# Probabilities times values: the eight products of a step go to the two output halves in turn

## The chip, the cores and the metric

The kernel runs on all eight cores of one Trainium2 chip; each core computes one half of the tokens of one of four batches, with no exchange between cores. The metric is the device time in microseconds (us) of the slowest core. Every time below is in us unless marked ns.

## The reference

A transformer layer on x of shape (4, 2048, 256), float32: a layer norm, then an attention branch and a mixture-of-experts branch, both added to x. The attention has 16 heads of 64 channels over 64 buckets of 32 tokens. Four heads are local (a bucket looks at itself and both neighbours), twelve are sorted (a bucket looks at itself and at a gated mixture of all buckets). Cut to what the change touches:

```python
local_out = jnp.einsum('bnij,bnje->bnie', attn, blv).reshape(b, lh, t, dh)
...
attn2 = jax.nn.softmax(dots2, axis=-1)
sink_out = jnp.einsum('buij,buje->buie', attn2, bv2).reshape(b, sh, t, dh)
out = jnp.concatenate([local_out, sink_out], axis=1)
out = out.transpose(0, 2, 1, 3).reshape(b, t, h * dh)
return out @ w_out + b_out
```

The second branch has 64 routed experts of 64 hidden units (top 8 of a softmax router) and two shared experts of 512.

## The kernel before

A core owns 1024 tokens, 32 buckets. Heads are worked in eight pairs p: pairs 0 and 1 are local, 2 to 7 sorted. One list, `SCHEDULE`, written out by hand in `schedule()`, holds all steps as tuples such as `("pv", p, k)`; each engine walks the same list and does its own part of each step, strictly in this order. A step of TensorE that fills a bank of PSUM takes the next of eight banks, waits that the bank's last user has been evicted (`wait_free`), and reports it full by a semaphore that the last instruction of the step increments (`full`).

The steps of a pair that matter here: `q` and `kv` (projections, three passes each, L556 to L558), `sorted` (the same for the mixed buckets, L556 to L558, evicted by L846 on ScalarE and L1008 on VectorE), `mix` (gate times tokens, L620, evicted by L875 on ScalarE and L1023 on VectorE), `s` (scores, L673 for sorted pairs, L660 and L663 for local ones), `v2` (values turned, L648), `max`, `exp`, `inv`, `mul` (softmax, on VectorE L1054, L1056, L1065, L1067, ScalarE L895, GpSimd L536), `pt` (probabilities turned, L681, evicted by L902 or L907 on ScalarE), `pv` (probabilities times values, L696), `op` (out projection) and `feat` (gate features, L720). While stage p projects and mixes pair p, the softmax, `pt`, `pv` and `op` of pair p - 1 are threaded between. Where a sorted pair precedes, `pv` 0 and `pv` 1 stand next to each other, `pv` 2 stands right before the next pair's `feat` (stages up to p = 6), `pv` 3 alone; for the local pairs all four stand apart; for pair 7, `pv` 0 and 1, then `pv` 2 and 3, stand together inside the start of the mixture of experts (steps `h`, `g`, `y`; L556 to L558, L941, L952, L1182, L1173, L1188, L541).

`outputs(p, k)` is the step `pv`. There are 8 x 4 = 32 of them, each with eight products: four pairs of buckets w = 4k + j by the two heads s. The product for head s goes to rows `half(s)` of the bank, partitions 0 to 63 or 64 to 127; its moving data are 64 columns of probabilities, its weights 64 columns of values over all 128 partitions. ScalarE (L913) and VectorE (L1072) evict the bank when the last of the eight is done.

The scores of a sorted pair (L673, line numbers of the loop L667 to L673) also write to the two halves, two products to one and two to the other in turn:

```python
for j in range(16):
    u = 16 * n + j
    jj = j // 2 % 2
    at = (j // 4 * 2 + j % 2) * 2 * W
    last = pe.matmul(outp[jj * DH:(jj + 1) * DH, at:at + 2 * W], qz[:, u].rearrange("p h q -> p (h q)"),
```

and so do the features, where `c` is innermost: two products to one half, two to the other (L720).

Of the kernel before, what the change touches and what calls it, by code (L numbers as in the profile page):

```python
# [187 lines left out]
def program(nc, a, out):  # L188
    with ExitStack() as ctx:
# [161 lines left out]
        def wait_evicted(eng, *step):  # L351

            eng.wait_ge(bank_free[PLAN.bank[step]], PLAN.fill[step])
# [4 lines left out]
        def psum(*step):  # L358
            return ps[:, PLAN.bank[step], :]
# [37 lines left out]
        def half(s):  # L397
            return slice(s * DH, (s + 1) * DH)
# [153 lines left out]
        def _(pe):  # L552
# [7 lines left out]
            def wait_free(*step):  # L560

                if PLAN.fill[step] > 1:
                    pe.wait_ge(bank_free[PLAN.bank[step]], PLAN.fill[step] - 1)

            def full(last, *step):
                last.then_inc(bank_full[PLAN.bank[step]], 1)
# [117 lines left out]
            def outputs(p, k):  # L684
                outp = psum("pv", p, k)
                wait_free("pv", p, k)
                wait_evicted(pe, "v2", p, k)
                wait_evicted(pe, "pt", p, k if p < LOCAL_PAIRS else k // 2)
                for s in range(2):
                    for j in range(4):  # L690
                        w = 4 * k + j
                        if p < LOCAL_PAIRS:
                            probs = pt[:, w * P:(w + 1) * P].rearrange("p (u h q) -> p h u q", u=2, h=2)[:, s]
                        else:
                            probs = ptz[:, w, :, s * W:(s + 1) * W]
                        last = pe.matmul(outp[half(s), j * 2 * W:(j + 1) * 2 * W], v2[:, w, half(1 - s)], probs, start=True, stop=True)  # L696
                full(last, "pv", p, k)
# [96 lines left out]
            def turn_outputs(t, r):  # L794
# [8 lines left out]
            pe.wait_ge(ident_in, 16)  # L803
            does = dict(
                warm=warm, xt=xt, kv=keys_values, q=queries, halo=halo, v2=v2_rows, s=scores, pt=turn_probs, pv=outputs, op=out_product,
                feat=features, logit=sort_logits, rt=turn_gate, mix=mix, sorted=sorted_kv,
                logits=logits, h=hidden, y=mixture, rows=turn_outputs,
# [482 lines left out]
```

## Time and profile before

| what | value |
|---|---|
| median of 3 runs | 532.73 us (532.52 to 533.09) |
| profiled execution, first to last instruction of its slowest core (core 4) | 530.8 us |
| the same for the other cores | 529.5 to 530.7 us |
| median of the runs over that span | 1.9 us |
| TensorE matmul busy | 507.0 us (96%), 3554 records |
| VectorE, ScalarE, GpSimd busy | 361.2, 284.3, 112.0 us |
| all L696 records | 512: 20.4 + 7.7 us busy |
| granted TensorE clock, mean | 0.988 on core 4, 0.988 to 0.993 on all |

The profiled execution was not timed apart from its span, so its own time is known by the span only; the runs that were timed lie 1.9 us above it. A float32 product of the program stands in the trace as two MATMUL records and two weight loads, so that a step `pv` of eight products is a group of 16 records. Records overlap: a record's own duration says little of what the next one waits, and the chain of work (each piece counted from the end of the one before) or the starts of the records say more.

### The profile page before, as it was taken

How to read it: one execution, taken by the hardware profiler on the slowest of the kernel's cores; microseconds unless marked ns; L12 is line 12 of the kernel's file. 1: busy time of each engine (PE TensorE's matmuls, PEld its weight loads, DVE VectorE, ACT ScalarE, POOL GpSimd, SP SyncE). 2: the span in 40 equal slices, each digit the busy share in tenths (PEclk: the TensorE clock that was granted, in tenths of full speed). 3: DMA queues.
4: the chain of work that ended last, by engine and by line, in shares of the span. 5: the costliest groups of instructions: out<-in, count | busy, mean ns of one | idle time of the engine just before them, and what ended most of it. 6: DMA issues, size and time to landing. Idle time of an engine off the chain costs nothing.

```text
span 530.8 us, 10988 instructions; the slowest of 8 cores (529.5 to 530.8 us)
## 1 busy us (share of the span) xinstructions
PE 507.0 (96%) x3554; PEld 432.9 (82%) x3554; DVE 361.2 (68%) x645; ACT 284.3 (54%) x512; POOL 112.0 (21%) x102
## 2 busy tenths in 40 slices
PE   4959989999999999999999999999999999999996
PEld 3857878988989999899899788888777777777774
DVE  4595677786776867857567232577777777777774
ACT  3616546456465574564667745554554554545552
POOL 4251315004031040030105202122112112122200
PEclk9969999999999999999999999999999999999999
DMA  8540060100101001200002001211111211211002
GB/s 221 150 80 0 11 77 2 46 2 1 47 2 47 2 1 46 82 1 1 1 4 80 18 23 41 59 41 40 61 40 41 60 41 40 60 41 41 0 2 79
DMA packets 14374, 21.66 MB, mean 41 GB/s; under 512 B 2800, under 2 KB 8048, under 8 KB 14320
## 3 DMA queue, kind: packets, MB, share of 16 engines
q1 hardware_dynamic: 14032, 20.38, 14.7%
q10 hardware_dynamic: 288, 0.59, 0.6%
q8 instruction: 31, 0.51, 0.4%
q14 instruction: 23, 0.19, 0.1%
HBM read 17.82 MB, written 1.05 MB: 36 GB/s over the span
## 4 chain that ended last, share of the span: by engine, by line
PE 62%; DVE 20%; issue 8%; ACT 7%; DMA 2%; DVEq 1%; ACTq 0%; POOL 0%; SPq 0%; POOLq 0%
PE ps L556 13%; PE ps L558 12%; PE ps L557 12%; PE ps L620 8%; DVE shared L1182 7%; PE ps L696 5%; DVE shared L1173 4%; ACT shared L941 2%; ACT mixed_h L932 2%; PE ps L648 2%; PE ps L673 2%; DVE wl L1188 2%; DMA xb<-in_x 2%; PE ps L681 1%; DVE pr L1056 1%
## 5 line engine op out<-in xcount | busy, mean ns | idle before, releaser
L952 ACT ACTIVATE wh<-shared 128x512 fp32r<-128x512 f32 x80 | 50.6, 633 | 96.5 <-DVE shared L1182 87.2
L1188 DVE TENSOR_TENSOR wl<-shared,wh 128x512 fp32r<-128x512 f32 x80 | 54.7, 684 | 61.8 <-ACT wh L952 61.8
L541 POOL TENSOR_TENSOR mixed_l<-work,mixed_h 128x512 fp32r<-128x512 f32 x40 | 51.9, 1300 | 187.9 <-ACT mixed_h L932 187.9
L1182 DVE TENSOR_TENSOR shared<-shared 128x512 f32<-128x512 f32 x64 | 60.3, 942 | 14.8 <-ACT shared L941 14.6
L556 PE MATMUL ps<-wh,mixed_h 128*128 128x512 f32 x160 | 64.5, 403 | 1.7 <-DVE wl L1188 1.5
L556 PE MATMUL ps<-xh,mixed_h 128*128 128x512 f32 x160 | 62.8, 393 | 0.0
L558 PE MATMUL ps<-wh,mixed_l 128*128 128x512 f32 x160 | 62.5, 391 | 0.0
L557 PE MATMUL ps<-wl,mixed_h 128*128 128x512 f32 x160 | 62.4, 390 | 0.0
L558 PE MATMUL ps<-xh,mixed_l 128*128 128x512 f32 x160 | 62.3, 390 | 0.0
L557 PE MATMUL ps<-xl,mixed_h 128*128 128x512 f32 x160 | 62.3, 389 | 0.0
L846 ACT ACTIVATE kv<-ps 64x256 f32<-64x256 f32 (+1 forms) x72 | 39.6, 621 | 38.9 <-PE ps L558 38.7
L941 ACT ACTIVATE shared<-ps,consts 128x512 f32<-128x512 f32 x80 | 54.0, 674 | 11.6 <-PE ps L558 10.2
L536 POOL TENSOR_TENSOR pr<-pr,rinv 128x512 f32<-128x512 f32 x20 | 20.8, 1042 | 181.3 <-DVE rinv L1067 181.3
L1008 DVE COPY kv<-ps 64x256 f32<-64x256 f32 (+1 forms) x72 | 44.8, 638 | 16.0 <-ACT kv L846 10.7
L620 PE MATMUL ps<-rt,rows_x 128*128 128x128 f32 x384 | 52.2, 286 | 0.0
L1023 DVE TENSOR_TENSOR mixed_l<-ps,mixed_h 128x512 fp32r<-128x512 f32 x48 | 32.4, 687 | 28.0 <-ACT mixed_h L875 27.9
L620 PEld LDWEIGHTS ps<-rt,rows_x 128*128 128x128 f32 x384 | 47.7, 196 | 1.2
L556 PEld LDWEIGHTS ps<-wh,mixed_h 128*128 128x128 f32 x160 | 30.0, 187 | 17.4 <-issue 12.1
L1173 DVE STREAM_SHUFFLE shared<-cwq 128x1024 f32<-128x1024 f32 x32 | 42.2, 1318 | 0.0
L556 PE MATMUL ps<-xh,wh 128*128 128x512 f32 x96 | 38.9, 405 | 0.0
L558 PE MATMUL ps<-xh,wl 128*128 128x512 f32 x96 | 37.6, 391 | 0.0
L557 PE MATMUL ps<-xl,wh 128*128 128x512 f32 x96 | 37.5, 390 | 0.0
(152 smaller groups left out, 1003.2 us busy)
## 6 DMA issues: line engine op xcount, KB each, us to landing
work<-in_block_w SPq DMA_DIRECT2D x40, 256.0 KB, 2.6
wst<-in_pair_w SPq DMA_DIRECT2D x7, 512.0 KB, 3.9
others<-in_x SPq DMA_DIRECT2D x2, 512.0 KB, 13.1
rows_x<-shared SPq DMA_DIRECT2D x8, 128.0 KB
rows_x<-others SPq DMA_DIRECT2D x8, 128.0 KB
out<-acc SPq DMA_DIRECT2D x4, 256.0 KB, 2.5
consts<-in_consts SPq DMA_DIRECT2D x1, 566.0 KB, 10.4
xb<-in_x SPq DMA_DIRECT2D x2, 256.0 KB, 5.7
```

Source lines behind the costliest of these rows:

```text
L541: nc.gpsimd.tensor_tensor(ffn_l[:, k % SLOTS, :], stage[:, k % SLOTS, :], ffn_h[:, k % SLOTS, :].bitcast(F32), ALU.subtract).then_inc(bloc ...
L556: pe.matmul(outp, ah, bh, start=start, stop=False)
L557: pe.matmul(outp, ah, bl, start=False, stop=False)
L558: return pe.matmul(outp, al, bh, start=False, stop=stop)
L620: last = pe.matmul(psum("mix", p, g, c)[:, j * P:(j + 1) * P], rows_x[:, GROUP * g + j, c::DC], rt[:].rearrange("p s r u -> p (s r u)"), s ...
L846: last = nc.scalar.activation(to, src, ACT.Copy)
L941: nc.scalar.activation(hid[:, n % 2, :], psum("h", k, t), ACT.Silu, bias=bias[:, k:k + 1]).then_inc(*free_of(("h", k, t)))
L952: nc.scalar.activation(gh[:, n % 2, :], hid[:, n % 2, :], ACT.Copy).then_inc(g_hi, 1)
L1008: last = nc.vector.tensor_copy(to, src)
L1173: nc.vector.stream_shuffle(cwb[:, r % 2, :], cwq[:], [r] * (E // 2)).then_inc(cwb_ready, 1)
L1182: nc.vector.tensor_tensor(src, src, cwb[:, r % 2, t * FT:(t + 1) * FT], ALU.mult).then_inc(hid_scaled, 1)
L1188: nc.vector.tensor_tensor(gw[:, n % 2, :], hid[:, n % 2, :], gh[:, n % 2, :].bitcast(F32), ALU.subtract).then_inc(g_ready, 1)
```

## The change

In `outputs(p, k)` the loop over the bucket pairs j becomes the outer one and the loop over the heads s the inner one. The same eight products with the same operands and the same places of output are issued; the order in which they go to the halves was 0 0 0 0 1 1 1 1 and is now 0 1 0 1 0 1 0 1. The last product, whose end reports the bank full, is (s = 1, j = 3) in both.

```diff
                 wait_evicted(pe, "pt", p, k if p < LOCAL_PAIRS else k // 2)
-                for s in range(2):
-                    for j in range(4):
-                        w = 4 * k + j
+                for j in range(4):
+                    w = 4 * k + j
+                    for s in range(2):
                         if p < LOCAL_PAIRS:
```

The order of instructions by engine, which names line, operation and tile but not the output half, is the same before and after on all five engines. On TensorE, in stage p = 3, the place where `pv` 0 and 1 of pair 2 stand together (`ps` is PSUM, `ptz` and `v2` the turned probabilities and values, `pr` the probabilities, `rows_x` the tokens, `rt` the gates; L681 is `pt`, L620 `mix`, L556 the start of `sorted`):

```order
L681 MATMUL ps<-consts,pr 128x128 x4
L620 MATMUL ps<-rt,rows_x 128x128 x4
L681 MATMUL ps<-consts,pr 128x128 x4
L620 MATMUL ps<-rt,rows_x 128x128 x4
L696 MATMUL ps<-ptz,v 64x64 x16
L620 MATMUL ps<-rt,rows_x 128x128 x8
L556 MATMUL ps<-mixed_h,wh 128x256
```

Nothing moves in or out of the row of 16 products; only their order within each eight is new. The same on TensorE where `pv` 2 stands before the features of the next pair (L720), a little later in the same stage:

```order
L557 MATMUL ps<-mixed_l,wh 128x256
L558 MATMUL ps<-mixed_h,wl 128x256
L696 MATMUL ps<-ptz,v 64x64 x8
L720 MATMUL ps<-xs,wst 64x32 x8
L620 MATMUL ps<-rt,rows_x 128x128 x8
L729 MATMUL ps<-sw,feat 32x128 x2
```

Here too the rows stand as before, with the eight products of L696 in the new order.

## Rows read from the trace of the kernel before

**Rows 1.** The page, parts 1 and 2: busy time; busy tenths and clock in 40 slices.

```profile
PE 507.0 (96%) x3554; PEld 432.9 (82%) x3554; DVE 361.2 (68%) x645; ACT 284.3 (54%) x512; POOL 112.0 (21%) x102
...
PEclk9969999999999999999999999999999999999999
```

**Rows 2.** Waits of TensorE, 50 to 310 us: total, times, longest.

```profile
PE ps L648 <- DVE work L1121: 1.0, 1, 1.0
PE ps L696 <- DVE kv L1008: 0.9, 1, 0.9
PE ps L681 <- DVEq L1060: 0.8, 1, 0.8
PE ps L681 <- POOL pr L536: 0.6, 2, 0.4
```

**Rows 3.** Line L696: duration ns min/median/max, first and last start.

```profile
L696 PE MATMUL ps<-ptz,v x384: 222/222/271, 123.6 to 306.2; 128*64 128x64 f32 x192
...
L696 PE MATMUL ps<-xb,v x128: 222/222/271, 54.8 to 98.4; 128*64 128x64 f32 x128
```

**Rows 4.** Chain of waits, 56 to 64 us: start, time, what.

```profile
56.31 0.90 PE ps L696 x16
...
58.79 0.61 PE ps L720 x16
...
60.30 0.90 PE ps L696 x16
```

**Rows 5.** Chain of waits, 144 to 149 us: scores of pair 3.

```profile
144.94 1.13 PE ps L673 x32
```

**Rows 6.** Chain of waits, 190 to 202 us: stage p = 5.

```profile
194.39 1.47 PE ps L696 x32
...
199.37 0.72 PE ps L696 x13
...
200.26 0.44 PE ps L720 x13
200.70 1.38 PE ps L620 x10
```

**Rows 7.** Timeline of TensorE, 199.25 to 200.7 us: start, us, instructions merged.

```profile
199.30 0.79 PE L696 MATMUL ps<-ptz,v 128*64 128x64 f32 x13
199.87 0.24 PE L720 MATMUL ps<-xs,wst 128*64 128x32 f32 x1
199.92 0.22 PE L696 MATMUL ps<-ptz,v 128*64 128x64 f32 x1
199.95 0.22 PE L720 MATMUL ps<-xs,wst 128*64 128x32 f32 x1
199.98 0.22 PE L696 MATMUL ps<-ptz,v 128*64 128x64 f32 x1
```

**Rows 8.** Timeline, 194.3 to 197.8 us: ScalarE, VectorE, TensorE, start of `sorted`.

```profile
196.56 0.69 DVE L1023 TENSOR_TENSOR mixed_l<-ps,mixed_h 128x512 fp32r<-128x512 f32 x1 [1.01 <-ACT mixed_h L875]
...
197.70 0.36 PE L556 MATMUL ps<-mixed_h,wh 128*128 128x256 f32 x1
```

**Rows 9.** Timeline, 250 to 252 us: VectorE's eviction and the scores behind it.

```profile
250.32 0.63 DVE L1008 COPY kv<-ps 64x256 f32<-64x256 f32 x1 [0.26 <-ACT kv L846]
...
251.09 1.09 PE L673 MATMUL ps<-kv,qz 128*64 128x64 f32 x29
```

**Rows 10.** Timeline, 61 to 69 us: ScalarE, GpSimd, VectorE after `pv` 0 of pair 0.

```profile
61.29 0.38 ACT L913 ACTIVATE aoh<-ps 128x256 fp32r<-128x256 f32 x1 [1.76 <-PE ps L696]
61.69 1.28 ACT L822 ACT_TABLE_LOAD   x1
...
66.20 1.82 POOL L519 TENSOR_TENSOR wl<-wst,wh 128x768 fp32r<-128x768 f32 x1
...
66.53 1.64 DVE L1099 TENSOR_TENSOR gl<-gl,gmax 32x128 f32<-32x128 f32 x1
```

**Rows 11.** Timeline, 338 to 380 us: VectorE's last product and TensorE behind it.

```profile
340.39 0.69 DVE L1188 TENSOR_TENSOR wl<-shared,wh 128x512 fp32r<-128x512 f32 x1 [2.03 <-ACT wh L952]
...
343.47 0.39 PE L556 MATMUL ps<-wh,mixed_h 128*128 128x512 f32 x1
...
378.33 0.66 DVE L1188 TENSOR_TENSOR wl<-shared,wh 128x512 fp32r<-128x512 f32 x1
...
379.14 0.47 PE L556 MATMUL ps<-wh,mixed_h 128*128 128x512 f32 x1
```

## Prediction

> **What bounds the kernel now.** I read the page first: TensorE is busy 96% of the span at full granted clock, the 2.4 GHz level, in all slices but the first [rows 1]. Then TensorE's waits between 50 and 310 us, where all 32 `pv` steps lie. The four largest entries make 3.3 us of 260 [rows 2], so TensorE's own stream sets the pace there, except for a stretch from about 66 to 87 us and one from 108 to 122 us in which VectorE's gate, router and softmax work is last. Then the products themselves: 384 + 128 = 512 records of L696, median 222 ns each [rows 3], far more than what one adds, since they overlap. So I took the chain of waits for their price: a lone `pv` costs 0.90 us for its 16 records [rows 4], two together 1.47 us for 32 [rows 6].
>
> **Why the order within a step can matter.** Two other steps have the same shape of weights (64 columns over 128 rows) but change the half more often. The features take 0.61 us for 16 records [rows 4], the scores 1.13 us for 32 [rows 5]; per record 35 to 38 ns, against 56 ns for a lone `pv`. The features' moving data are 32 columns, not 64, but the scores' are 64 as in `pv`. Also, 32 records of `pv` cost less than twice 16: 1.47 against 1.80 us. And where features follow a `pv`, L720 starts at 199.87, before L696 records of 199.92 and 199.98 that stand ahead of it in program order [rows 7]. I read this so: each half takes its records one after another, some 56 ns apart, and the two halves run side by side, but TensorE looks only a few instructions ahead. In half-by-half order the second half idles while most of the first four products run; its head start on the next step is what makes the pair cheaper. In alternating order both always have something.
>
> The Trainium skill, page "TensorE: Matmul & The Clock Gate", Part 3, The mechanism, says that a weight load overlaps matmuls in flight only when the row group differs. Both halves here use all 128 rows, so by that rule nothing would overlap better and the change would be worth 0, not the sum below. The scores, with the same rows, ran 32 records in 1.13 us [rows 5], which I take to decide against it.
>
> **The change part by part.** Nothing is added or removed; waits, banks, increments and all other engines' orders stay. Only the time from a step's first to its last product changes.
>
> - Lone steps: pair 0 has 4, pair 1 has 3, pairs 2 to 5 have 1 each, pair 6 has 2: 13. Each goes from 0.90 to 0.61 us, the nearest row with 16 alternating records [rows 4]: 0.29 us each, 3.77 us. Bounds: nothing, if 64 columns do not overlap as 32 do, and 0.34, if a lone step costs half of the scores' 1.13.
> - Steps followed by features: 5 (pairs 1 to 5). Now the two overlap already: from 199.37 to 200.70 is 1.33 us for 32 records [rows 6]. After, 32 records that alternate throughout cost 1.13 [rows 5]: 0.20 each, 1.0 us. Bounds 0 and 0.29.
> - Double steps: 7 (pairs 2 to 6 once, pair 7 twice). 1.47 [rows 6] to 1.13 [rows 5]: 0.34 each, 2.38 us. Bounds 0 and 0.40: records in turn two and two fit the short look-ahead better than the scores' four and four.
>
> Sum on TensorE: 3.77 + 1.0 + 2.38 = 7.15 us.
>
> What takes some of it back is who is late next.
>
> - Behind a double step in stages p = 4 to 7 stands the first `sorted`. It starts at 197.70 and waits for VectorE's L1023, which ends at 196.56 + 0.69 = 197.25 [rows 8]. That eviction hangs on ScalarE's series of `pt` and `mix` evictions, which starts at the end of `q`, before the double step. From an eviction's end to TensorE's start takes at least 0.14 where it binds: 250.32 + 0.63 = 250.95, start 251.09 [rows 9]. So `sorted` can come forward 197.70 - 197.25 - 0.14 = 0.31 and not 0.34. Four times 0.03: 0.1 us lost.
> - In pair 0 the gate's L1099 takes 1.64 us and ends at 68.17, just after GpSimd's L519 ends at 68.02. The latter hangs, through the table load and square root at 61.69 and the norm of the last tokens, on ScalarE's L913 at 61.29, which waits for the third `pv` [rows 10]. After L1099 VectorE is last until about 87 us. So the first three steps' gain of 0.87 passes through and the fourth's 0.29 is lost.
> - The second stretch of VectorE work, from 108 us, starts behind an eviction of `sorted` that TensorE feeds, so it moves forward as a whole. The scores behind L1008, where TensorE waits at the minimum [rows 9], are the same: L1008 waited for ScalarE, which waited for TensorE. Cost 0, and if VectorE's backlog there stood instead, see the first rival.
> - In the mixture of experts TensorE first has plenty ahead of it: L1188 ends at 341.08, its reader starts at 343.47. By 379 the gap is at the minimum: 378.99 to 379.14 [rows 11]. ScalarE and VectorE set the pace there. But VectorE was idle 2.03 us before the L1188 of 340.39, waiting for ScalarE and through it for TensorE, so their series starts when TensorE lets it, and moves forward with it. Cost 0.
>
> Net: 7.15 - 0.1 - 0.29 = 6.76 us. The profiled span of 530.8 becomes 524.0; the timed median lies 1.9 above that span, so 532.73 - 6.76 = **526.0 us**.
>
> **The rivals.** A fifth of a percent, 1.1 us, is about what a measurement of this kernel can tell from no change.
>
> 1. *Another engine's series keeps the place.* If the waits on VectorE's L1008 and on the gate chain are set by VectorE's own backlog, then the gain of all `pv` 3 (6 x 0.29 = 1.74), of the steps before features (1.0) and of pair 0 altogether (0.87) is lost: 6.76 - 3.61 = 3.15, giving 529.6 us. For it: VectorE is 68% busy [rows 1] and the gap is minimal at several scores. Against: it was idle 0.26 right before the L1008 at 250.32, waiting for ScalarE [rows 9].
> 2. *No more overlap than now.* The 64 columns of alternating products, or the weights, serialize; each step costs what it does. Change 0, 532.7 us. The skill's rule named above would give this; the scores' row speaks against it. That the new order is not what reaches the engine belongs here too; the instruction rows cannot show halves.
> 3. *A change of half has a price, slower.* A record has 222 ns at the median and 271 at most [rows 3]. If every change of half restarted a stream at 0.05 us, and the halves did not overlap, each step would have seven changes in place of one: 32 x 6 = 192 more, 9.6 us, 542.3 us. With the overlap gained it decides from 6.76 / 192 = 0.035 us per change. Against: the scores have seven changes in each 16 products and cost 35 ns per record in all.
>
> **How the numbers follow.** Forecast case 0.82: 6.76, with per-step bounds (0.40 for doubles adds 0.1 to 0.4; lone steps at 0.34 add 0.6) giving 525.0, and 527.3 if every step saves a fifth less than the rows it is priced by. Rival 1, wholly or in part: 0.10, 527.3 to 530.5. Rival 2: 0.04. Rival 3: 0.03. Other small outcomes under 1.1 us: 0.01. The range of 8 in 10 runs from 524.9 to 528.8, taking in part of rival 1. Faster 0.92, same 0.05, slower 0.03.
>
> **What would show it.** In the profile after, the chain should have L696 x16 at about 0.61 us and x32 at 1.07 to 1.13; a `pv` with features at 1.13; and each stage of sorted pairs shorter by some 0.8 us. The first `sorted` of stages 4 to 7 should sit 0.14 to 0.15 behind L1023's end. L1099 near 66 us should still end with GpSimd's L519. From 373 us the same pace as now, 6.8 us earlier. If L696 x16 stays at 0.90, rival 2 holds; if it shrinks and the span doesn't follow, rival 1; if it grows, rival 3.

## The result and the profile after

The changed kernel took 525.84 us (median of 5, 525.54 to 541.75), the one before 532.68 on the same chip: a ratio of 0.9876, 95% interval 0.9863 to 0.989, so 6.8 us or 1.2% faster. The run at 541.75 was disturbed and plays no part in the ratio, and such runs are left out of every median below.

The slowest core of the profiled execution has a span of 523.9 us. To compare like with like I stay with core 4, which the rows of before are from; its span is 523.8, against 530.8.

First the chain of waits of the changed kernel, core 4, pieces from three stretches (56 to 64, 141 to 147 and 185 to 199 us; start, time, what), for [rows 4], [rows 5] and [rows 6]:

```profile
57.43 0.61 PE ps L720 x16
58.95 0.61 PE ps L696 x16
...
141.35 1.13 PE ps L673 x32
...
189.98 1.08 PE ps L696 x32
...
194.66 0.62 PE ps L696 x16
195.27 0.49 PE ps L720 x16
195.76 2.08 PE ps L620 x16
```

A lone `pv` (16 records) now costs what the features cost, 0.61 us instead of 0.90. Two together cost 1.08 instead of 1.47, less than the scores' 1.13, which did not change. A `pv` with features costs 0.62 + 0.49 = 1.11 instead of 1.33, and L720 no longer stands mixed among the last records of L696.

The timeline of the changed kernel's core 4, VectorE and TensorE between 190 and 193.3 us, for [rows 8]:

```profile
192.16 0.69 DVE L1023 TENSOR_TENSOR mixed_l<-ps,mixed_h 128x512 fp32r<-128x512 f32 x1 [1.01 <-ACT mixed_h L875]
...
193.00 0.36 PE L556 MATMUL ps<-mixed_h,wh 128*128 128x256 f32 x1
```

The eviction ends at 192.85 and `sorted` starts 0.15 us later, where it stood 0.45 us behind before: it waits at the minimum now. And the timeline near 64 us, VectorE and GpSimd, for [rows 10]:

```profile
64.62 1.91 DVE L1099 TENSOR_TENSOR gl<-gl,gmax 32x128 f32<-32x128 f32 x1
...
64.58 1.81 POOL L519 TENSOR_TENSOR wl<-wst,wh 128x768 fp32r<-128x768 f32 x1
```

L1099 comes earlier relative to L519 than it did and takes 1.91 us instead of 1.64, ending 0.14 us behind L519 (66.53 against 66.39) just as before (68.17 against 68.02). TensorE's waits between 50 and 310 us, for [rows 2]:

```profile
PE ps L648 <- DVE work L1121: 1.3, 1, 1.3
PE ps L696 <- DVE kv L1008: 0.9, 1, 0.9
PE ps L681 <- DVEq L1060: 0.8, 1, 0.8
PE ps L681 <- POOL pr L536: 0.6, 2, 0.4
```

The first has grown from 1.0 to 1.3; the three others are the same. Last, the mixture of experts, the same L1188 and its reader on TensorE as the second pair of [rows 11]:

```profile
370.65 0.67 DVE L1188 TENSOR_TENSOR wl<-shared,wh 128x512 fp32r<-128x512 f32 x1
...
371.46 0.47 PE L556 MATMUL ps<-wh,mixed_h 128*128 128x512 f32 x1
```

The gap is at the minimum, 0.14 us, as before; the stretch has kept its pace and only starts earlier.

**A measure that resolves 0.1 us.** The start-up before about 50 us differs by up to 1.7 us between executions of the same core. So I compare the distance on core 4 from the start of the L681 group near 52 us to the start of the last L800 group. The timelines of the kernel before and after give:

```profile
52.94 0.30 PE L681 MATMUL ps<-consts,pr 128*128 128x128 f32 x1 [0.78 <-DVEq L1060]
...
525.88 1.06 PE L800 MATMUL ps<-consts,xb 128*128 128x128 f32 x8 [0.69 <-ACT xb L959]
```

```profile
52.16 0.63 PE L681 MATMUL ps<-consts,pr 128*128 128x128 f32 x4 [0.77 <-DVEq L1060]
...
518.20 1.06 PE L800 MATMUL ps<-consts,xb 128*128 128x128 f32 x8 [0.69 <-ACT xb L959]
```

That is 472.94 and 466.04 us: 6.90 us less. The other seven cores have 472.89 to 473.02 before and 466.06 to 466.20 after, and gain 6.76 to 6.96 each, so a difference below about 0.1 us is not read from this one core. The product at 379.14 before and 371.46 after stands at 326.20 and 319.30 from the same start, also 6.90 apart. The table has this distance on core 4 for every kernel; times are medians, "(one)" is a single run, and the last column is the time of the kernel before on the same chip.

| kernel | distance, us | against before | time, us | before, us |
|---|---|---|---|---|
| before | 472.94 | | 532.68 | |
| changed | 466.04 | -6.90 | 525.84 | 532.68 |
| e1, two and two | 466.88 | -6.06 | 526.4 | 532.86 |
| e2, three and three, then one and one | 469.36 | -3.58 | 529.8 (one) | 532.86 |
| e3, fourth step of pair 0 alone | 472.94 | 0.00 | 533.6 (one) | 532.86 |
| e4, scores in turn too | 465.66 | -7.28 | 525.75 | 532.86 |
| e5, third step and features ahead | 465.43 | -7.51 | 525.09 | 532.97 |
| e6, pair 2's weights split early | 464.57 | -8.37 | 524.70 | 532.97 |
| e7, e4 to e6 together | 463.37 | -9.57 | 524.45 | 533.88 |
| e8, before, with the split of e6 | 471.62 | -1.32 | 533.1 (one) | 533.88 |
| e9, all in one half | 480.08 | +7.14 | 542.0 (one) | 533.88 |

### The profile page after: what moved, and what is told of

It is laid out like the page before. It is cut to its first block, busy times and chain, and to the rows that moved or that the text cites. A ratio compares the mean times of both kernels' runs of the same rounds, so it can differ in the third digit from the quotient of the medians.

```text
span 523.9 us, 10988 instructions; the slowest of 8 cores (520.7 to 523.9 us)
## 1 busy us (share of the span) xinstructions
PE 500.4 (96%) x3554; PEld 426.2 (81%) x3554; DVE 360.6 (69%) x645; ACT 283.5 (54%) x512; POOL 112.0 (21%) x102
## 4 chain that ended last, share of the span: by engine, by line
PE 60%; DVE 21%; issue 8%; ACT 7%; DMA 1%; DVEq 1%; ACTq 0%; POOL 0%; SPq 0%; POOLq 0%
PE ps L556 13%; PE ps L558 12%; PE ps L557 12%; PE ps L620 9%; DVE shared L1182 8%; DVE shared L1173 4%; PE ps L696 4%; ACT shared L941 2%; ACT mixed_h L932 2%; PE ps L648 2%; PE ps L673 2%; DVE wl L1188 2%; DMA xb<-in_x 1%; PE ps L681 1%; DVE pr L1056 1%
## 5 line engine op out<-in xcount | busy, mean ns | idle before, releaser
L1188 DVE TENSOR_TENSOR wl<-shared,wh 128x512 fp32r<-128x512 f32 x80 | 54.6, 683 | 61.4 <-ACT wh L952 61.4
L556 PE MATMUL ps<-wh,mixed_h 128*128 128x512 f32 x160 | 64.5, 403 | 1.8 <-DVE wl L1188 1.5
L556 PE MATMUL ps<-xh,mixed_h 128*128 128x512 f32 x160 | 62.8, 392 | 0.0
L620 PE MATMUL ps<-rt,rows_x 128*128 128x128 f32 x384 | 52.2, 286 | 0.0
L1023 DVE TENSOR_TENSOR mixed_l<-ps,mixed_h 128x512 fp32r<-128x512 f32 x48 | 32.1, 685 | 24.6 <-ACT mixed_h L875 24.6
L620 PEld LDWEIGHTS ps<-rt,rows_x 128*128 128x128 f32 x384 | 47.7, 196 | 1.2
L556 PEld LDWEIGHTS ps<-wh,mixed_h 128*128 128x128 f32 x160 | 30.0, 187 | 17.6 <-issue 12.2
L556 PE MATMUL ps<-xh,wh 128*128 128x512 f32 x96 | 39.2, 408 | 0.0
```

Of the source, the lines that this page charges most:

```text
L556: pe.matmul(outp, ah, bh, start=start, stop=False)
L620: last = pe.matmul(psum("mix", p, g, c)[:, j * P:(j + 1) * P], rows_x[:, GROUP * g + j, c::DC], rt[:].rearrange("p s r u -> p (s r u)"), s ...
L1188: nc.vector.tensor_tensor(gw[:, n % 2, :], hid[:, n % 2, :], gh[:, n % 2, :].bitcast(F32), ALU.subtract).then_inc(g_ready, 1)
```

## The experiments

The theory: the two output halves are two streams that run side by side, each taking a record every 58 ns; TensorE looks only a few records ahead, so long runs to one half starve the other. The starts of the single records lie behind it (the trace does not name the half). In the `pv` step at 56.24 us of the kernel before they come at 0, 106, 165, 223, 281, 287, 340, 394, 398, 452, 456 and 510 ns, and then one by one, 58 to 59 ns apart, to 744: one stream, then two, then one. In the changed kernel they come in pairs 6 to 7 ns apart, a pair every 58 ns, and end at 464. Rivals: the number of changes of half matters by itself; or nothing overlaps and it is something else.

**e1: two and two.** In the changed kernel's `outputs`:

```diff
-                for j in range(4):
+                for s, j in ((0, 0), (0, 1), (1, 0), (1, 1), (0, 2), (0, 3), (1, 2), (1, 3)):
                     w = 4 * k + j
-                    for s in range(2):
...
```

The lines left out stand one level further out and are otherwise the same.

> The eight products of each step go to the halves as 0 0 1 1 0 0 1 1, as the scores do. Theory (each half takes a record every 58 ns, TensorE looks four records ahead of the oldest that has not started): a lone step's first to last start stays near 0.46 us, so the chain shows L696 x16 at 0.61 to 0.62 us and x32 at 1.08 to 1.13, like the changed kernel; time within 0.5 us of it, about 526. Rival (a step's time falls evenly with the number of changes of half: one change 0.90, seven 0.62): three changes give 0.80 us a lone step and the whole kernel gains 2.3 of the 6.8 us, about 530.4.

Measured, chain of waits, core 4 (the product stands on L695 in e1 and e2):

```profile
56.08 0.66 PE ps L695 x16
...
122.08 1.13 PE ps L695 x32
```

The double step is as the theory said, and the same as the scores; the lone one is 0.66 us, 0.05 above it. The rival's 0.80 is far off: going from one change of half to three, of the seven in the changed kernel, brings not a third of the gain but 88% of it (6.06 of 6.90). The time, a median of 526.4 and a ratio of 0.9873 (0.9852 to 0.9894), agrees. The theory's 0.61 for the lone step is missed too: a run of two products, four records, loses 0.05 us, once a step and once in a double step. In the starts the second stream has, besides the long first gap that every stream has (106 ns), one more gap of 99 ns in place of 58; the runs do not show why.

**e2: three and three, then one and one.** The same edit with the order (0, 0), (0, 1), (0, 2), (1, 0), (1, 1), (1, 2), (0, 3), (1, 3): three changes of half again, but longer runs.

> Order of halves 0 0 0 1 1 1 0 1. It has three changes of half like the order 0 0 1 1 0 0 1 1, but runs of three products, six records. Theory (look-ahead of four records): half 1 cannot start before the third record of half 0 starts, at 0.16 us, first to last start 0.62 us, so L696 x16 takes 0.77 us in the chain and x32 some 1.23. Rival (number of changes decides): the same as the order two and two, 0.80 or whatever that shows. With a look-ahead of six records it would be 0.61, with three 0.83.

```profile
55.88 0.78 PE ps L695 x16
...
122.55 1.25 PE ps L695 x32
```

0.78 and 1.25, expected 0.77 and 1.23. With the same number of changes as e1 it costs 0.12 us more a step, so the number does not decide; the length of the runs does. In the starts, the first record of the second half begins at 170 ns, 5 ns behind the third record of the first half (165); before, with runs of eight records, it begins at 287, 6 ns behind the fifth (281). Both times it is the record four places ahead in the order that has just started.

**e9: all eight in one half.**

```diff
-                        last = pe.matmul(outp[half(s), j * 2 * W:(j + 1) * 2 * W], v2[:, w, half(1 - s)], probs, start=True, stop=True)
+                        last = pe.matmul(outp[half(0), j * 2 * W:(j + 1) * 2 * W], v2[:, w, half(1 - s)], probs, start=True, stop=True)
```

> The changed kernel with all eight products of a pv step written to output half 0, so the second head's attention output is left out. Theory (one half takes a record every 58 ns, the two halves side by side): first to last start 0.106 + 14 x 0.058 = 0.92 us, L696 x16 at 1.07 us in the chain and x32 at 2.00, longer than half by half (0.90, 1.47). Rival (what differs between orders is the number of changes of half, at 0.05 us less per change, and there is no overlap of halves): with no change at all 0.94 us, and twice that for two.

```profile
55.49 1.07 PE ps L696 x16
...
124.02 2.01 PE ps L696 x32
```

The serial price, as the theory had it (1.07 and 2.00). With no second half, the steps cost more than half by half (0.90, 1.47), so even the order before had some overlap. One half's stream takes 2.01 - 1.07 = 0.94 us for 16 more records, 59 ns each; alternating, 32 records take 1.08, and 16 more cost 1.08 - 0.61 = 0.47, or 29 ns: two streams. In e9 the products of the two heads also go to the same place, one over the other; that is not what spaces the records, as those of the kernel before that go to different places of one half start the same 58 ns apart.

**e3: the fourth step of pair 0 alone.** Only `("pv", 0, 3)` alternates, 31 steps go half by half. In the changed kernel's `outputs` (the lines below again one level further out):

```diff
-                for j in range(4):
+                for s, j in (((m % 2, m // 2) if (p, k) == (0, 3) else (m // 4, m % 4)) for m in range(8)):
                     w = 4 * k + j
-                    for s in range(2):
...
```

> Only the fourth step pv of pair 0 goes to the halves in turn, all 31 others half by half. Theory: TensorE is 0.28 us earlier from 63.5 us on, and all of it is lost at the v2 step of pair 1 near 72 us, which waits for VectorE's turned logits, themselves behind L1099 and GpSimd's L519; from there on no gain, span as before. Rival (the series on VectorE is fed by that step too): the 0.28 us stays to the end.

Timeline of TensorE, before and then e3 (the number in brackets is idle time, and who ended it):

```profile
69.47 0.60 PE L648 MATMUL ps<-consts,kv 128*128 128x128 f32 x4
...
72.18 0.63 PE L648 MATMUL ps<-consts,kv 128*128 128x128 f32 x4 [0.98 <-DVE work L1121]
```

```profile
51.75 0.63 PE L681 MATMUL ps<-consts,pr 128*128 128x128 f32 x4 [0.77 <-DVEq L1059]
...
68.00 0.60 PE L648 MATMUL ps<-consts,kv 128*128 128x128 f32 x4
...
70.98 0.63 PE L648 MATMUL ps<-consts,kv 128*128 128x128 f32 x4 [1.25 <-DVE work L1120]
```

From the L681 group, the third L648 group is at 16.53 before and at 16.25 in e3, 0.28 us earlier; the fourth is at 19.24 and 19.23. The idle time has grown by 0.27, and the distance to the end is the same to 0.01 us. The whole gain of that step is swallowed by that one wait.

**e6 and e8: what swallows it.** In the schedule, `("splitw", 2)`, whose L519 was in the way, moves ahead of `("norm", 4)`, in e6 on the changed kernel and in e8 on the one before (cut from longer lines):

```diff
-("op", 0, 2), ("norm", 4), ("logit", 2),
+("op", 0, 2), ("splitw", 2), ("norm", 4), ("logit", 2),
...
-("turnl", 0), ("op", 0, 3), ("splitw", 2), ("v2", 1, 0),
+("turnl", 0), ("op", 0, 3), ("v2", 1, 0),
```

> The changed kernel, with GpSimd's split of pair 2's weights put ahead of its norm of the last tokens, into the 7 us in which GpSimd idles. Theory (the gate's L1099 takes 1.64 us in place of 0.27 because it stands still while GpSimd's L519 runs): L1099 takes about 0.27 us, VectorE's stretch to 87 us starts up to 1.4 us earlier, and the fourth pv step's 0.28 us passes too; 1.0 to 1.6 us faster, about 524.5. Rival (L1099 waits for data or for ScalarE): it still takes 1.64 us, and no change.

> The kernel before, half by half, with pair 2's weights split early. Theory (L519 stood in the way of L1099, and that alone swallowed the fourth step's gain): from 52 us to the last product 1.2 us less than before, and the distance to the changed kernel with the same split is 6.9 + 0.28 = 7.2 us, not 6.9. Rival (the fourth step's gain is lost to something else as well): the distance stays 6.9.

Timeline of GpSimd and VectorE in e6, and VectorE in e8:

```profile
56.31 1.83 POOL L519 TENSOR_TENSOR wl<-wst,wh 128x768 fp32r<-128x768 f32 x1
...
63.77 0.28 DVE L1099 TENSOR_TENSOR gl<-gl,gmax 32x128 f32<-32x128 f32 x1
```

```profile
66.14 0.28 DVE L1099 TENSOR_TENSOR gl<-gl,gmax 32x128 f32<-32x128 f32 x1
```

With L519 out of the way, L1099 takes 0.28 us in both. e6 is 1.47 us shorter than the changed kernel, its time 524.70 (ratio 0.9846, interval 0.9829 to 0.9862, just clear of the changed kernel's); e8 is 1.32 shorter than before (expected 1.2). The distance between e6 and e8 is 471.62 - 464.57 = 7.05 us, between the 7.2 of the theory and the 6.9 of its rival: 0.15 of the fourth step's 0.28 comes through on core 4. On cores 5, 6 and 7 the same subtraction gives 0.20, 0.29 and 0.23. So L519 was most of what took the fourth step's gain; whether a rest is taken by something else lies at the limit of this measure, and the runs do not settle it.

**e5: the third step and the features ahead of the first sorted.**

```diff
-        s += [("sorted", p, 0), ("pv", prev, 2), *feat,
+        s += [("pv", prev, 2), *feat, ("sorted", p, 0),
```

> The changed kernel, with pv 2 of the pair before and the next pair's features put ahead of the first sorted of each stage instead of behind it. Theory (in stages 4 to 7 the first sorted waits at the minimum for L1023, which takes back 0.095 us of each double step): with 1.1 us of other work between, that wait goes and the step at which 0.095 us is lost four times is not there; 0.38 us faster than the changed kernel, about 525.4. Rival (evictions that now come in another order hold something later, such as mix or the scores): same or slower by up to 1 us.

The distance falls by 466.04 - 465.43 = 0.61 us, the time to 525.09 (0.9855, interval 0.9839 to 0.9872, which overlaps the changed kernel's). Between the traces the four stages 4 to 7 each give 0.09 us, 0.37 in all, as expected. Stage 2 gives another 0.32, where the second and third `pv` of pair 1 now stand next to each other and run, with the features, as one row of products to halves; that I had not counted. Of this sum 0.08 is lost again, most of it behind 289 us.

**e4: scores in turn.**

```diff
-                    for j in range(16):
+                    for j in [4 * m + i for m in range(4) for i in (0, 2, 1, 3)]:
```

> The changed kernel, and the 16 scores of each of the 12 score steps go to the halves one by one instead of two by two. Theory: a score step's first to last start falls from 0.98 to 0.93 us, as the double pv step now shows, 0.05 us each, 0.55 us in all at most; TensorE waits at the minimum right before three of the steps but not after them, so nearly all should be seen: about 525.3. Rival (the 0.05 us more of the scores comes from their moving data, not from the order): no change, 525.8.

```profile
141.68 1.08 PE ps L673 x32
...
143.35 1.08 PE ps L673 x32
```

Each of the 12 steps falls from 1.13 to 1.08, the price of the double `pv`; the 0.05 was the order, not the data. The distance falls by 0.39 of the 0.55 expected. The first two steps' gain is gone by 117 us, in VectorE's stretch; the ten later steps keep 0.04 each. The time, 525.75, cannot be told from 525.84.

**e7: all three.** The edits of e4, e5 and e6 on the changed kernel.

> The changed kernel with all three: scores one by one, pv 2 and the features ahead of the first sorted, pair 2's weights split early. Their gains in the traces of core 4 from 52 us to the last product were 0.38, 0.61 and 1.47 us. Theory (they lie at different places of one series and add): 2.4 us less than the changed kernel in the trace, about 523.4 us. Rival (with less work in TensorE's way another engine's series holds it): 1.5 us or less, 524.3 or more.

The distance is 463.37, 2.67 us less than the changed kernel (the three alone add up to 2.47). The time is 524.45 against 533.88 for before on that chip: 0.9822, interval 0.9809 to 0.9836, which does not overlap the changed kernel's. The absolute 523.4 was missed because that chip's kernel before stood at 533.88, 1.2 us above the 532.68 that the forecast of e7 was built on: there cores 0 to 3 are the slowest, with a distance of 464.53 to 465.15 us in e7 against 463.34 to 463.37 on cores 4 to 7. This version beats both.

## Why the prediction was right, and where its sizes were off

The time was forecast at 526.0 and came to 525.84. By steps:

- *Lone steps*: 13 at 0.29, measured 0.28 from the starts of the records (0.90 to 0.61 or 0.62 in the chain). 3.64 us instead of 3.77.
- *Steps before features*: 0.20 forecast, 0.23 measured (1.33 to 1.10, from the starts of L696 at 194.59 and L620 at 195.69), 1.17 instead of 1.0.
- *Double steps*: 0.34 forecast, 0.39 measured, 2.73 instead of 2.38. The term was sized by the scores; the text named 0.40 as the bound for shorter runs, and e1 and e4 show that the scores lose exactly this 0.05 to their runs of two products.
- *The wait behind a double step*: L1023 binds in stages 4 to 7 as forecast, but takes back 0.09 each time, 0.36 instead of 0.1, since the double steps give 0.39 while the room was the same 0.3. This and the point before nearly cancel, by the same cause: of all seven double steps 2.37 us come through, against 2.28 forecast.
- *The fourth step of pair 0*: lost, 0.28, as forecast (0.29); e3 shows it alone, e6 and e8 show that L519 is most of it.
- *All else passes*: the lead over before is 6.90 us at the product of 371.46 and 6.90 at the end. That VectorE and ScalarE set the pace from 371 us on costs nothing, since their series starts when TensorE lets it.

Sum of the measured terms: 3.64 + 1.17 + 2.73 - 0.36 - 0.28 = 6.90, which is the difference of the distances. Rival 1, VectorE's own backlog, holds at none of the places it named; of pair 0 only the fourth step's share is lost, which the forecast had. Rival 2 is refuted by the chain. Rival 3 is refuted by it too: the steps with most changes of half are the cheapest. One reading was off and bore on nothing: in [rows 1] the slice in which the granted clock is below full is the third, some 27 to 40 us, not the first; the first `pv` starts at 54.76.

By the rule of the Trainium skill, "TensorE: Matmul & The Clock Gate", Part 3, The mechanism, weight loads overlap matmuls in flight only where row groups differ. The measurement differs, and it decides: with all 128 rows in both halves, 32 records with their loads take 1.08 us alternating and 2.01 in one half (e9).

## What to carry to other kernels

Where products have weights of 64 columns and go to two halves of a bank, issue them in turn, one by one: here runs of two cost 0.05 us, runs of three 0.16, runs of four 0.28 us per step of eight float32 products. Price such an edit by a row of the same trace that already has the order wanted, then walk down the engine's stream and ask, at each wait behind the shortened step, how far its releaser is from being late and whether that releaser is itself fed by the step. An engine that sets the pace later on does not swallow a gain made earlier if its series begins behind the engine that became faster.

## What the runs showed of the hardware that was not expected

VectorE's L1099, a product of 32 x 128 elements, took 0.28 us with GpSimd idle (e6, e8), but 1.64 and 1.91 us when GpSimd's L519 started before it, and ended 0.14 to 0.15 us behind L519 each time. So it reads as standing until L519 is done, not as running more slowly. The Trainium skill, "SBUF — State Buffer", section SBUF: two separate sides, says that VectorE operations with two inputs in SBUF and GpSimd operations that read it take one port pair exclusively, for the whole instruction; the three durations agree.

TensorE's look-ahead across halves is short. Runs of six records (e2) and of eight (the kernel before) both let the other half start just when the record four places ahead has started, and e2 costs what a window of four records would give within 0.02 us. That such a window is the whole rule is not shown: runs of four records (e1) should then cost nothing and cost 0.05 us.
